# A new order in an image kernel with two similarity layers: block order, banks of partial sums, prologue, layer entry and tail

**Profiler page.** The page is one execution under the profiler, slowest core; times in us unless marked ns, Lnnn a source line. Parts: engine busy times, 40 slices in busy tenths (PEclk is TensorE's granted clock), DMA queues, the critical chain, the costliest instruction groups (busy, mean ns, idle before and its releaser), DMA issues.

```text
span 435.9 us, 5651 instructions; the slowest of 8 cores (433.3 to 435.9 us)
## 1 busy us (share of the span) xinstructions
PE 419.8 (96%) x2136; PEld 168.4 (39%) x2136; DVE 368.1 (84%) x307; ACT 288.0 (66%) x274; POOL 36.4 (8%) x38
## 2 busy tenths in 40 slices
PE   5988999999999999999998999999999999999996
PEld 5666333333333333333365333333333333333373
DVE  2777999898898988878978999898878988888975
ACT  1515996666767767578526996666767767678523
POOL 4200920000000000000001900000000000000010
PEclk8898999999999999999998999999999999999999
DMA  7500268988874888738810279988874888748801
GB/s 191 162 1 2 61 147 233 235 197 205 194 176 74 223 213 215 179 82 202 201 55 6 62 158 231 231 198 198 192 179 80 220 220 208 179 76 216 207 27 24
DMA packets 42042, 67.10 MB, mean 154 GB/s; under 512 B 5344, under 2 KB 11808, under 8 KB 42016
## 3 DMA queue, kind: packets, MB, share of 16 engines
q1 hardware_dynamic: 42016, 66.76, 64.1%
HBM read 3.83 MB, written 0.26 MB: 9 GB/s over the span
## 4 chain that ended last, share of the span: by engine, by line
PE 86%; DVE 3%; POOL 3%; DMA 3%; ACT 2%; SPq 1%; issue 1%; DVEq 0%; ACTq 0%
PE PS L1069 25%; PE PS L1089 24%; PE PS L1037 14%; PE PS L1038 12%; PE PS L920 2%; PE PS L961 2%; PE PS L884 2%; POOL XS L484 2%; DMA X<-in_x_dram 2%; POOL XR L482 2%; DMA turned_P<-Pq 1%; DVE X L789 1%; PE PS L1143 1%; PE PS L1103 1%; PE PS L984 1%
## 5 line engine op out<-in xcount | busy, mean ns | idle before, releaser
L768 DVE STREAM_TRANSPOSE Pq<-P 128x2048 f32<-128x2048 f32 (+1 forms) x64 | 234.9, 3686 | 18.7 <-ACT P L573 12.3
L563 ACT ACTIVATE R<-PS 128x1024 f32<-128x1024 f32 (+1 forms) x144 | 137.6, 1001 | 85.2 <-PE PS L1038 84.8
L1069 PE MATMUL PS<-P,TW 128*64 128x512 f32 (+1 forms) x560 | 129.0, 581 | 0.0
L573 ACT ACTIVATE P<-R 128x2048 f32<-128x2048 f32 (+1 forms) x68 | 126.3, 1861 | 0.0
L1037 PE MATMUL PS<-XS 128*128 128x512 f16 (+1 forms) x288 | 108.3, 379 | 4.0 <-DVE XR L752 2.3
L1089 PE MATMUL PS<-turned_P,TW 128*64 128x512 f32 (+1 forms) x464 | 109.6, 590 | 0.2 <-DMA turned_P<-Pq 0.2
L1038 PE MATMUL PS<-XR,XS 128*128 128x512 f16 (+1 forms) x288 | 108.0, 377 | 0.0
L789 DVE SCALAR_TENSOR_TENSOR X<-PS,y_unscale,X 64x512 f32<-64x512 f32 (+1 forms) x84 | 60.9, 725 | 21.1 <-PE PS L1089 11.9
L1069 PEld LDWEIGHTS PS<-P,TW 128*64 128x64 f32 x560 | 39.5, 137 | 75.4 <-issue 74.2
L1037 PEld LDWEIGHTS PS<-XS 128*128 128x128 f16 x288 | 28.1, 98 | 81.6 <-issue 49.5
L1089 PEld LDWEIGHTS PS<-turned_P,TW 128*64 128x64 f32 x464 | 28.1, 136 | 58.0 <-issue 56.2
(11 more groups left out here) (110 smaller groups left out, 159.6 us busy)
## 6 DMA issues: line engine op xcount, KB each, us to landing
turned_P<-Pq SPq DMA_DIRECT2D x224, 256.0 KB, 4.6
turned_P<-Pq SPq DMA_DIRECT2D x32, 64.0 KB, 2.1
turned_P<-in_strips_dram SPq DMA_DIRECT2D x3, 512.0 KB, 11.5
XR<-XS SPq DMA_DIRECT2D x20, 64.0 KB, 1.9
X<-in_x_dram SPq DMA_DIRECT2D x4, 256.0 KB, 4.4
turned_P<-in_strips_dram SPq DMA_DIRECT2D x1, 640.0 KB, 10.4
XS<-XR SPq DMA_DIRECT2D x8, 64.0 KB, 2.0
out_dram<-X SPq DMA_DIRECT2D x4, 64.0 KB, 2.0
```

The source lines that it names most:

```text
L563: nc.scalar.activation(tiles_of(Rr[at % R_SLOTS], step, e), PS[:, bank:bank + 2, 0:cols].rearrange("p z (c n) -> p z c n", n=HALF_BANK), A ...
L573: nc.scalar.activation(Pp[at % P_SLOTS][:, cols], Rr[at % R_SLOTS][:, cols], ACT.Square).then_inc(sq_done, 1)
L768: nc.vector.transpose(Pq[n % Q_SLOTS][:, 0:squares].rearrange("p (b j k r) -> p k j b r", b=QUADS, j=tiles, k=tiles), Pp[at % P_SLOTS][:, ...
L1069: ins = mm(sums.rearrange("p (c n) -> p c n", n=HALF_BANK), TW[:, half, tile, :], tiles_of(Pp[at % P_SLOTS], step, jj // HALF_TILES)[:, jj ...
```

**Timings so far.**

- time, median of 3 runs: 436.89 us (436.73 to 438.32)
- profiled execution, its own time: 438.34 us
- span of its slowest core (core 2): 435.9 us
- spans of the eight cores: 433.3 to 435.9 us
- mean granted TensorE clock, core 2: 0.983
- TensorE busy: 419.8 us, 96%
- VectorE busy: 368.1 us, 84%
- ScalarE busy: 288.0 us, 66%
- GpSimd busy: 36.4 us, 8%
- TensorE's listed waits for turned blocks: 0.2 us, once
- TensorE's listed waits for VectorE's crossed low part, ahead of the first similarity: 2.3 us, twice
- TensorE's listed waits for VectorE's mean and variance: 4.6 us, 3 times, longest 4.0 us
- ScalarE table loads: 1.28 us at the start, 1.28 us in the tail

**Reference program.**

```python
def _L1_conv_ref(x, W):                       # L2 is the same with another W
    t = jnp.einsum('bhwc,cd->bhwd', x, W).reshape(B, hw, C)
    xf = x.reshape(B, hw, C)                  # hw = 4096 pixels, C = 64 channels
    inv_norm = jax.lax.rsqrt(jnp.maximum(jnp.sum(xf * xf, axis=-1, keepdims=True), EPS))
    xn = xf * inv_norm
    sim = jnp.einsum('bic,bjc->bij', xn, xn)  # symmetric, 4096 x 4096
    sim = jnp.power(jax.nn.relu(sim), GAMMA)  # GAMMA = 2
    y = jnp.einsum('bij,bjc->bic', sim, t)
    return y.reshape(B, H, Wd, C)
...
x = x + _L0_conv_ref(_gn(x), L0_conv_kernel, L0_conv_bias)   # 3x3 convolution
x = x + _L1_conv_ref(_gn(x), L1_conv_W)                      # _gn: group norm, 32 groups
x = x + _L2_conv_ref(_gn(x), L2_conv_W)
x = x + _L3_conv_ref(_gn(x), L3_conv_W_in, L3_conv_conv_w, L3_conv_conv_b, L3_conv_W_out)
```

**Modification.** The columns of groups 2 and 4 take their later groups in another order, and the turned partial sums that have a bank of their own are listed anew:

```diff
+LATER_GROUPS = {2: (6, 7, 4, 5), 4: (7, 6), 6: ()}
...
-            order += inner + [(a, q) for a in range(g + COLUMNS, GROUPS) for q in own]
+            order += inner + [(a, q) for a in LATER_GROUPS[g] for q in own]
...
+QUADS_AHEAD_OF = (1, 3)
...
-Y_BANKS, Z_BANKS = (4, 5), (6, 7)
-PARTIALS = [(g, a) for g in range(0, GROUPS, COLUMNS) for a in range(g + COLUMNS, GROUPS)]
+PARTIALS = [(0, a) for a in range(COLUMNS, GROUPS)] + [(2, 6), (2, 7), (4, 7)]
+Y_BANKS = (4, 5, 4, 5, 6, 7, 4, 5)
+Z_BANKS = (6, 7, 6, 7, 6, 7, 6, 7, 5)
...
-LOW_AHEAD_OF_POOL = 2
-SPREAD_PLACES = ((4, 0), (0, 0), (4, 1), (4, 2))
-SPREAD_TOGETHER = (2, 3)
+SPREAD_BANK = 4
+VALUES_BEHIND_SPREAD = 1
...
-START_WARM = 13
+START_WARM = 19
-WARM_PRODUCTS = ((0, 8), (10, 3), (6, 8), (10, 12))
+WARM_PRODUCTS = ((0, 14), (10, 3), (6, 8), (10, 10))
```

So there are 9 separate partial sums per layer instead of 12. SyncE issues the first two turned blocks' DMAs between those of the keys of the second half. GpSimd starts on the second half's keys once VectorE has squared the first two blocks:

```diff
-                pool.wait_ge(lo_ready[0], layer * CHUNKS + LOW_AHEAD_OF_POOL)
+                pool.wait_ge(whole_ready, (layer + 1) * SQUARES_BY_DVE)
```

Group norm, value weights and pixel norms take 1/sqrt on ScalarE, and VectorE's reciprocals go:

```diff
-                nc.scalar.activation(gstd[:], PS[:, 4, 0:1], ACT.Sqrt, bias=eps[:]).then_inc(std_ready, 1)
+                nc.scalar.activation(rstd0[:], PS[:, 4, 0:1], ACT.Abs_reciprocal_sqrt, bias=eps[:]).then_inc(std_ready, 1)
...
-                        nc.scalar.activation(nrm[:], n2[:], ACT.Sqrt).then_inc(nrm_ready, 1)
+                        nc.scalar.activation(nrm[:], n2[:], ACT.Abs_reciprocal_sqrt).then_inc(nrm_ready, 1)
...
-                nc.vector.reciprocal(rstd0[:], gstd[:])
...
-                link(nc.vector.reciprocal(nrm[:], nrm[:]))
```

At a layer's entry the last batch of value products and its copy go behind the spreads, the first low part goes ahead of the second chunk of unit vectors, the last low part behind the first square, and the first similarity products wait for less:

```diff
+                high_part(0)
+                for n in range(VALUE_BATCHES - VALUES_BEHIND_SPREAD, VALUE_BATCHES):
+                    copy_values(n)
+                high_part(1)
                 relu(0, [0])
...
                 unit_vectors(0)
+                low_part(0)
                 unit_vectors(1)
-                for i in range(CHUNKS):
+                for i in range(1, CHUNKS - 1):
+                    unit_vectors(i + 1)
                     low_part(i)
...
                         mm(PS[:, bank, 0:cols], keys, XS[:, queries], start=True, stop=False)
+                        if step == 0 and jj == 0:
+                            continue
+                        if step == 0 and jj == 1:
+
+                            pe.wait_ge(first_hi_crossed, layer + 1)
+                            pe.wait_ge(first_lo_crossed, layer + 1)
+                            mm(PS[:, bank - 1, 0:cols], XS[:, (j - 1) * 128:j * 128], XR[:, queries], start=False, stop=True)
```

In the tail, the three tokens ahead of a core's quarter are normalised and masked by VectorE instead of GpSimd, the tokens are split piece by piece, and all output products follow the last piece:

```diff
+            tokens_before()
+            first_tokens(0)
+            mask_tokens_before()
+            for n in range(OWN):
+                if n + 1 < OWN:
+                    first_tokens(n + 1)
+                split_tokens(n)
...
-                if n >= 2:
-                    out_product(n - 2)
-            for n in range(OWN - 2, OWN):
+            for n in range(OWN):
                 out_product(n)
```

More of the change, by code:

```diff
@@ L123, in turned_until @@
     return [k for k in TURNED if k + (FIRST_TURN_LAG if k < FIRST_COLUMN else TURN_LAG) == step]
+SQUARES_BY_DVE = 2
 def squared_by_dve(step):
-    return step < 2
+    return step < SQUARES_BY_DVE
 def steps_done(kind, layer, step, others=False):
@@ L138, in partial_of @@
     first = g - g % COLUMNS
-    return PARTIALS.index((first, a)) if a >= first + COLUMNS else None
+    return PARTIALS.index((first, a)) if (first, a) in PARTIALS else None
 def sum_order():
@@ L169, with bank_of, bank_user_before @@
 LAST_TO = ("y", GROUPS - 1)
-LAST_BANKS = (Y_BANKS[(GROUPS - 1) % len(Y_BANKS)], PAIRS[0])
+LAST_BANKS = (Y_BANKS[GROUPS - 1], PAIRS[0])
 LAST_ADDED = {group_of(to): to for added in EMPTIED for to in added}
+def bank_of(to):
+    return (Z_BANKS if to[0] == "z" else Y_BANKS)[to[1]]
+def bank_user_before(to):
+    earlier = [other for other in FIRST_SUM if bank_of(other) == bank_of(to) and
+               SUMS.index((*FIRST_SUM[other], other)) < SUMS.index((*FIRST_SUM[to], to))]
+    return max(earlier, key=lambda other: SUMS.index((*FIRST_SUM[other], other)), default=None)
 FIRST_KEYS = {a: step for step, (a, g) in reversed(list(enumerate(BLOCKS)))}
@@ L179 @@
 SQUARED_BY_DVE = (slice(3 * BANK, HT), slice(2 * BANK + BANK // 2, 3 * BANK))
-LOW_AHEAD_OF_POOL = 2
-SPREAD_PLACES = ((4, 0), (0, 0), (4, 1), (4, 2))
-SPREAD_TOGETHER = (2, 3)
+SPREAD_BANK = 4
+VALUES_BEHIND_SPREAD = 1
 def spread_place(i, tile):
-    first, at = SPREAD_PLACES[i]
-    return first + tile, slice(at * 128, (at + 1) * 128)
+    return SPREAD_BANK + tile, slice(i * 128, (i + 1) * 128)
 VBATCH = 4
@@ L338, in value_sums @@
         def value_sums(v):
-            return PS[:, v, :].rearrange("p (k h d) -> p h k d", h=HALVES, d=C)
+            return PS[:, VALUES_ORDER.index(v), :].rearrange("p (k h d) -> p h k d", h=HALVES, d=C)
         consts_loaded, placed_loaded, ssm_w_loaded = (
@@ L427, in _, with place_quads @@
                     sp.dma_start(XR[0:C, own], XS[C:HC, own]).then_inc(queries_moved[i], 16)
-                for i in range(CHUNKS):
[L429 to L434, removed]
+                def place_quads(step):
                     n = nth_turned(layer, step)
@@ L444, in _ @@
                                          "r (b n) -> r b n", b=QUADS)).then_inc(turned[slot], 16)
+                for i in range(CHUNKS):
+                    if i in QUADS_AHEAD_OF:
+                        place_quads(TURNED[QUADS_AHEAD_OF.index(i)])
+                    cols = chunk(CHUNKS + i)
+                    sp.wait_ge(hi_ready[1], layer * CHUNKS + i + 1)
+                    sp.dma_start(XS[0:C, cols], XR[C:HC, cols]).then_inc(keys_moved[i], 16)
+                    sp.wait_ge(lo_ready[1], layer * CHUNKS + i + 1)
+                    sp.dma_start(XR[0:C, cols], XS[C:HC, cols]).then_inc(queries_moved[CHUNKS + i], 16)
+                for step in TURNED[len(QUADS_AHEAD_OF):]:
+                    place_quads(step)
             for n in range(OWN):
@@ L485, in _ @@
                         lo_ready[1], 1)
[L488 to L496, removed]
         @block.scalar
@@ L522, in _ @@
             act.wait_ge(wstd_in, 1)
-            nc.scalar.activation(w_pow[:], w_pow[:], ACT.Sqrt).then_inc(wstd_ready, 1)
+            nc.scalar.activation(w_pow[:], w_pow[:], ACT.Abs_reciprocal_sqrt).then_inc(wstd_ready, 1)
             for layer in range(LAYERS):
@@ L538, in _, with copy_values @@
                                          scale=rstd[:]).then_inc(hsq_ready, 1)
-                for n, v in enumerate(VALUES_ORDER):
+                def copy_values(n):
+                    v = VALUES_ORDER[n]
                     if n == 1:
                         act.wait_ge(n2max_ready, layer + 1)
-                        nc.scalar.activation(nrm[:], n2[:], ACT.Sqrt).then_inc(nrm_ready, 1)
+                        nc.scalar.activation(nrm[:], n2[:], ACT.Abs_reciprocal_sqrt).then_inc(nrm_ready, 1)
                     act.wait_ge(t_ready, layer * VALUE_BATCHES + n + 1)
@@ L545, in _ @@
                         tw_ready, 1)
+                for n in range(VALUE_BATCHES - VALUES_BEHIND_SPREAD):
+                    copy_values(n)
                 def high_part(i):
@@ L573, in square @@
                     nc.scalar.activation(Pp[at % P_SLOTS][:, cols], Rr[at % R_SLOTS][:, cols], ACT.Square).then_inc(sq_done, 1)
-                for i in range(CHUNKS - 1):
-                    high_part(i)
+                high_part(0)
+                for n in range(VALUE_BATCHES - VALUES_BEHIND_SPREAD, VALUE_BATCHES):
+                    copy_values(n)
+                high_part(1)
                 relu(0, [0])
-                high_part(CHUNKS - 1)
+                high_part(2)
                 relu(0, [1])
+                high_part(3)
                 for step in range(STEPS):
@@ L661, in scale_value_weights @@
                 link(nc.vector.tensor_scalar(mirrored, bits, EXPONENT, None, ALU.bitwise_xor))
-                nc.vector.scalar_tensor_tensor(out=w_scaled[:], in0=w_diag, scalar=T_SCALE / 2, in1=w_sq[:],
+                nc.vector.scalar_tensor_tensor(out=w_scaled[:], in0=w_diag, scalar=T_SCALE * 2, in1=w_pow[:],
                                                op0=ALU.mult, op1=ALU.mult).then_inc(wscaled_ready, 1)
@@ L669, in output_scales @@
                 for l in range(LAYERS):
-                    ins = nc.vector.scalar_tensor_tensor(out=w_sq[:, l, :], in0=w_pow[:, l, :],
-                                                         scalar=1.0 / (T_SCALE * P_SCALE), in1=ident,
+                    ins = nc.vector.scalar_tensor_tensor(out=w_pow[:, l, :], in0=w_sq[:, l, :],
+                                                         scalar=1.0 / (4 * T_SCALE * P_SCALE), in1=ident,
                                                          op0=ALU.mult, op1=ALU.mult)
                 link(ins)
-                link(nc.vector.tensor_reduce(out=y_unscale[:], in_=w_sq[:], axis=mybir.AxisListType.X, op=ALU.add))
```

(54 more changed lines are left out.)

8 lines of the change are left out of this document (2 added, 6 removed).

**Predicted.** TensorE was taken to bound the main stages, busy 420 of 436 us, with gains only in short serial stretches. 2.6 + 0.3 + 1.9 = 4.8 us less gave 432.1 us, 8 times in 10 between 429.8 and 434.6.

**Outcome.** The edit hardly moved the run time (-0.45%).

The changed kernel takes 435.02 us (median of 20 runs), the kernel before 436.9 us (median of 20 runs). The ratio is 0.9955, 95% interval 0.9943 to 0.9968: faster by 0.45%, about 2 us. My range was 429.8 to 434.6 us, so the time lies 0.4 us above its upper end.

What follows compares the result with a forecast made beforehand.

Steps and rivals of the forecast that it cites:

- layer entries: Start of both similarity layers: first similarity 1.3 us earlier, ScalarE keeping about 1.0, clock adding perhaps 0.3; 2.6 us for two.
- tail: End of the kernel: taps 1.2 us earlier with tokens on VectorE, no output products between pieces; 1.9 us altogether.
- the two longer warm-ups: Prologue: 28 warm instructions fit ahead of the strips only at full clock; counted zero, with up to 2 us of loss.
- group norms: Four group norms lose a small reciprocal each: 0.3 us less in all.
- Partial sums: Similarity layers: three of twelve VectorE additions per layer saved, some 3 us, beside TensorE's path, so counted as nothing.
- The slower side: New ScalarE function needs its own table: eight reloads of 1.28 us cost about 10 us, about 442 us; slower 0.05.

**Why the prediction was right in part and missed the time.**

**Main cause.** The kernel gained 1.9 us where I forecast 4.8. Two steps failed: I priced the layer entries and the tail too high, and I counted zero for the two longer warm-ups of TensorE in the prologue.

*The sizes.* With both warm-ups put back to their old lengths and all else changed, the kernel took 434.79 us, ratio 0.9933 to the kernel before (0.9920 to 0.9946), a gain of 2.9 us. That kernel holds just what I had priced at 4.8 us (entries 2.6, group norms 0.3, tail 1.9), so some 1.9 us of the missing 2.9 are sizes. Part of this may be waits for turned blocks inside the layers, up to 2.4 us on one core, which that kernel has and whose cause is open.

*The prologue.* The whole change has 0.9955 (0.9943 to 0.9968), so the two longer warm-ups together cost about 0.2%, some 1.0 us, though the two intervals overlap by a little. They pull in opposite ways. With the start kept at 19 products and only those behind the first group norm put back from 14 to 8, the kernel took 433.37 us, 0.9894 (0.9876 to 0.9911): the longer start brought 1.4 us, and the six products behind the norm cost 2.7 us by the ratios, or 1.6 us beside a kernel of the same series that has all 14 (435.0 us, with the old block order and banks). In the old kernel the two longer warm-ups together changed nothing that was measured (1.0006, 0.9986 to 1.0026). That 433.37 us lies 4.4 us below the kernel before, near the forecast 4.8, is luck: the over-sized terms are as they were, and the longer start, for which I had counted zero, fills the gap.

The six products behind the norm cost two things:

- *At the lower clock they hold up the convolution, and the slowest core counts.* 28 instructions take 3.37 us at a granted clock of 1.00 and 5.95 us on the core where the clock had fallen. That core started the convolution at 17.56 us instead of 13.4 to 15.4 and ended last, at 435.0 us, while the median core ended at 431.5. So late a start was rare: in three more kernels with both longer warm-ups (24 cores) the latest was 16.26 us. But in all four kernels 20 of 32 cores started after 15 us, and with the longer start and 8 products none of 16 did (13.27 to 14.67 us). I had written that 28 fit only at full clock, and then gave the case no weight, as if one core stood for eight. Which cores keep the clock differs between executions: with one and the same prologue (19 and 8 products) three of eight kept it between 10 and 15 us in one kernel's profile and seven of eight in another's. The Trainium skill, TensorE: Matmul & The Clock Gate, Part 1, says that the point at which the clock changes differs from run to run of one kernel. These two profiles agree, though the two kernels differ further on.
- *They move an instruction fetch onto a transfer that ends a layer.* TensorE's last sums of the first similarity layer wait for the last turned block. In the changed kernel one 16 KB fetch falls into that transfer, and the stretch to the next norm's mean product grew from 6.25 us to between 6.78 and 7.28 us on all cores. The old kernel with only the longer prologue has the wait too; the changed kernel with old order and banks keeps it; with 8 products it is gone; and with six warm products put in later, with an early convolution, it is back (6.57 to 7.53 us). In all 40 cores with the longer stretch the fetch starts within 0.7 us of the last sums' start, in the 24 others at least 2.7 us after it. So it goes with the place of the fetch, not with the order of blocks or the late start. How the packet delays the block (the engine that it occupies, or the queue) was not shown. The Trainium skill, Runtime: NRT & Kernel Launch, Instruction fetch mechanics, says that instructions come in 16 KiB blocks of 256 through the sequencer's own DMA queue and that the cost is mostly hidden. The size agrees; here it was not hidden, and 0.5 to 1.0 us of it stood on the path of the changed kernel.

**Layer entries: right mechanism, over-sized.** I forecast the first similarity 1.3 us earlier, a gain of 1.0 us after ScalarE and 0.3 us more from the clock, 2.6 us for two layers, and 0.3 us for the group norms. From the norm's mean product to the first similarity it took 9.64 us instead of 11.09 on cores at full clock, so 1.45 us earlier. But ScalarE took back 0.7 us, not 0.3: the copy of the last values, 0.60 us, now stands between its unit vectors, and the rectifications run one behind the other, so TensorE's listed waits for them grew from 1.5 to 3.9 us over both layers. Gained at the first direct sum at full clock: 0.75 us in layer 1 and 0.7 us in layer 2, 1.45 us in all. The clock adds to that on some cores only. In layer 2 two of eight cores needed 21.0 us before instead of 20.1; after, all needed 19.4. In layer 1 the clock fell on five cores before and on four after, at 1.55 us or more each. With it the mean of the eight cores gained 1.04 and 0.93 us, 1.97 us where I had 2.9.

**Tail: right direction, over-sized.** I forecast 1.9 us; from the last norm's mean product to the end it is 15.0 us before and 13.8 after, 1.2 us. The taps started 1.0 us earlier, by tokens masked on VectorE, and the output products behind the last piece shortened tap to last addition by 0.75 us; then the end came later behind the last addition by 0.55 us (2.9 instead of 2.35, medians of the cores), with SyncE's four stores issued in one row of 2.48 us. With the old order of output products put back alone the stretch was 14.9 us.

**Partial sums: right.** I counted nothing for three additions fewer per layer. They took VectorE's additions from 60.9 to 51.9 us, more than the some 3 us that I had named, and left the stretch between first and last sums at 168.3 us; with the old order and banks put back alone the kernel took 435.0 us, ratio 0.9933 (0.9917 to 0.9950), not told apart from the whole change.

**The slower side: did not occur.** The new ScalarE function needed no reload: the profile shows two table loads of 1.28 us, at the start and in the tail, as before. The group norms' small gain lies within the entries: from a norm's mean product to the first value product it is 0.05 us in each layer.

**The sum.** The parts of the span, as differences after minus before in us, for the mean of the eight cores and for the slowest core of each profile (core 2 before, core 4 after), which is what the metric sees:

| | mean core | slowest core |
|---|---|---|
| second norm reached | -0.35 | +2.17 |
| entry of layer 1 | -1.04 | -0.72 |
| layer 1 | -0.21 | -0.32 |
| its end, with the fetch | +0.74 | +0.71 |
| entry of layer 2 | -0.93 | -1.60 |
| layer 2 and its end | +0.31 | +0.06 |
| tail | -1.36 | -1.20 |
| span | -2.84 | -0.90 |

So on the slowest core of these two profiles the entries and the tail brought 3.5 us, and the prologue and the fetch took 2.9 back. This is one execution of each kernel; over all of them the time fell by 1.9 us.

**What to carry to other kernels.**

On a program whose time is that of its slowest core, size a warm-up by the core on which the clock has fallen: warm products that fit a gap only at full clock become a delay on the core that counts. Put warm products where the queue is idle until its data come, and count them at the lower clock. After any change of the instruction count, look at the places where the path hangs on one last transfer, since an instruction fetch may have moved onto it. When one part of a change comes out near the forecast, check its terms one by one before calling it right. Adding busy time to an engine or taking it off says nothing until the stretch between two milestones changes: 9 us of VectorE went here and no time came of it.

**What the runs showed of the hardware.**

- An instruction fetch of 16 KB on a DMA queue can lie on the path: 0.5 to 1.0 us at the end of a layer on all eight cores of the changed kernel, 0.2 to 1.5 us over five kernels (stretch 6.49 to 7.74 us), with the fetch in the same place in each of the five and in none of three others (6.24 to 6.44 us).
- Longer warm-up at the start did not secure the clock. With 19 products at the start, the cores that kept a granted clock of 1.00 between 10 and 15 us were six of eight in the changed kernel's profile, two with the old banks, four with the old order of output products, three and seven in the two kernels with 8 products behind the norm, and none in the old kernel; with 13 at the start, none in two profiles.
- GpSimd's part of the keys, moved behind VectorE's first two squares, no longer overlaps them. One square fell from 3.13 to 2.29 us, and GpSimd's mean for a multiplication of 64x512 from 1.67 to 1.05 us. The Trainium skill, SBUF — State Buffer, SBUF: two separate sides, says that VectorE with two SBUF inputs and a GpSimd instruction that reads SBUF lock each other out of a shared pair of ports; the two rows agree. What this step brought in time was not shown, since no run took it back alone.
